# Two VectorE steps of an attention kernel become products with the identity on TensorE, and the order of all steps is new

## The chip, the cores and the metric

The kernel runs on the 8 cores of one Trainium2 chip. Each core has its own engines: TensorE (matrix products), VectorE, ScalarE, GpSimd (called POOL in the profile) and SyncE (which issues transfers). The metric is the time of one launch on the device in microseconds, that of the slowest core. The cores do not talk to each other; each computes 4 of the 32 samples.

## The reference, cut to what matters

Two layers, each an attention and an expert layer, on `x` of 32 x 56 x 128 with a context of 32 x 1500 x 128:

```python
x = x + L0_xattn(layernorm(x), ctx)        # gate * char2sub + (1 - gate) * sub2char
x = x + L0_ffn(layernorm(x))               # 8 experts, the top 2 weighted, and 2 shared
x = x + L1_xattn(ctx, ctx, layernorm(x))   # q + softmax(q k) v, with q = layernorm(x) @ wi
x = x + L1_ffn(layernorm(x))               # 8 experts of 176, the top 2, and a shared one of 352
```

In the first attention `char2sub` (c2s in the kernel) is the attention of x over the context, and `sub2char` (s2c) an attention of two picked context rows for each token over x. `gate` is a sigmoid of both. With the sigmoid written as a tanh, what is added to x is `s2c + 0.5 * (1 + tanh) * (c2s - s2c)`. In the second attention the output, `o1`, is `(q + attention) @ wi` and is added to x.

## The kernel before, in words

A core's 4 samples are 2 pairs, s = 0 and 1. A pair fills the 128 partitions (64 for each sample, 56 used). All data is f32; a product of f32 operands stands in the trace as two matmuls.

All work is cut into named steps, and one hand-kept table of words, `STEPS`, gives their order. Each engine's program runs through the whole table and executes its own part of each step, so the table sets the order on every engine at once, while semaphores let the engines run apart. A word is a kind with its indices, as `score:0,1,2` (layer 0, pair 1, chunk 2 of the context).

Every step whose product is read by another engine takes a bank of a ring of six PSUM banks (`ring`, `RING`), in the order of the table. `await_ring` makes TensorE wait until the bank's last content has been read, `ring_filled` tells the readers that it is filled, and `emptied(name)` is the semaphore by which a reader frees it. Banks 6 and 7 hold the sums over the context and the sums of the expert layers, one per pair.

The steps of an attention, for each pair, with their engines:

- `stats` and `norm`: layer norm on VectorE (L806 bn_stats, L809, L811 var, L821 or L823), with the power -0.5 on POOL (L460). `xnT`: transposed by TensorE (L484), copied by ScalarE (L708).
- `qk` or `qw`: x times the fused query weights (L490); `score`: three chunks of 500 keys (L499); `max`: VectorE reads a chunk with its maximum (L906); `top`; `exp`: ScalarE (L729); `turn` and `turnd`: transposes on TensorE (L484), copied by ScalarE or VectorE; `sum`: three chunks of products with the context's rows (L517); `avg`: VectorE divides (L945, L948); `on`: transposed, and copied to `onT` by ScalarE.
- In the first attention also: `kc`, `qs`, `vc`, `s2` (L490, the small attention of s2c), VectorE's steps on s2 (L856 to L860), `s2exp` on ScalarE, `s2mix` on VectorE (L866 to L874), `p2` (transpose of its result), `s2c`; `gate` (two products into one bank, L655 and L657, and a tanh on ScalarE, L750); `c2s` (L490, then L953 on VectorE) and `mix` (L960, L962), whose result is x.
- In the second: `o1` (L490), whose bank VectorE adds to x (L792).

The steps of an expert layer: `tile` (two products, of 224 columns for both pairs, or of 112 for one, a "half tile", L528), its activation on ScalarE (L762 as a tanh, L764), `hu` on VectorE (L1040 only for the tanh form, L1042), `lg`, `softmax`, `rank`, `gates`, `gt` for the router, `inner` and `innerd` (the gate spread over rows, L687, multiplied in by POOL or VectorE), `down` (L550), `add` (L1057).

`fuse` steps multiply weights with each other (`fuse:2`, wiT by wiT, serves the second attention). `warm` steps are products of ones whose result nobody reads.

The stretch from an attention's last sum to the first product on xnT of pair 1 is called a tail below: avg, on, gate, c2s, mix, stats, norm, xnT in the first, and avg, on, o1, stats, norm, xnT in the second. TensorE's order in it holds products of pair 0, which is ahead.

SyncE issues all loads of the context at the start, first `cols` (for the scores), then twelve of `rows` (L401, for the sums: pair, chunk and half), then weights.

## Time and profile before

| | |
|---|---|
| Time, median of 3 runs | 95.15 us (94.73 to 96.75) |
| The profiled execution | 94.86 us |
| Its span, slowest core (core 2) | 93.0 us |
| Spans of the cores | 92.1 to 93.0 us |
| Granted TensorE clock | 1.000 on all cores |
| TensorE busy | 84.8 us (91%) |
| VectorE busy | 55.2 us (59%) |
| ScalarE busy | 39.7 us (43%) |
| POOL busy | 15.8 us (17%) |

The span runs from the first to the last instruction of a core; the time of the execution is 1.9 us longer. "Busy" counts the time in which at least one instruction of the engine is under way; matmuls overlap, so their durations (0.27 us and more for one of 128 columns) are longer than the distance between them. The chain of waits is followed back from the last instruction, at each step to what released it.

### The profile page before, as it was taken

What the parts mean: (1) busy time and instruction counts of PE and PEld (TensorE: products, weight loads), DVE (VectorE), ACT (ScalarE), POOL (GpSimd) and SP (SyncE); (2) the same over time, 40 slices, a digit from 0 to 9 for tenths busy, and PEclk for the clock granted to TensorE, in tenths of its full rate; (3) what the DMA queues carried; (4) which work ended last, traced back from release to release, by engine and by line L of the source; (5) the groups of instructions that cost most, each with busy time, mean ns of one, the idle gap of its engine ahead of it and who ended that gap; (6) DMA issues with size and microseconds to landing.
All of it is one profiled execution on the core that took longest, in us unless ns stands there. A gap on an engine that the chain in (4) does not pass through costs nothing.

```text
span 93.0 us, 1994 instructions; the slowest of 8 cores (92.1 to 93.0 us)
## 1 busy us (share of the span) xinstructions
PE 84.8 (91%) x677; PEld 69.9 (75%) x677; DVE 55.2 (59%) x207; ACT 39.7 (43%) x108; POOL 15.8 (17%) x40
## 2 busy tenths in 40 slices
PE   5998779998999889999999988999979899999990
PEld 5997514627888678998999623598949699989980
DVE  0155056598419446689786694755837888667211
ACT  2203200937951042484741619785024395465100
POOL 7122030000000202000884020000012000037600
DMA  1989899999999999999820000000000000000001
GB/s 23 241 193 285 268 298 337 331 293 337 312 330 362 319 274 308 336 321 275 248 84 0 0 0 0 0 7 4 0 0 0 0 7 0 0 0 0 11 0 56
DMA packets 5354, 13.62 MB, mean 146 GB/s; under 512 B 512, under 2 KB 2816, under 8 KB 5088
## 3 DMA queue, kind: packets, MB, share of 16 engines
q1 hardware_dynamic: 5056, 12.57, 44.3%
q10 hardware_dynamic: 288, 0.92, 3.7%
q8 instruction: 6, 0.10, 0.5%
q14 instruction: 4, 0.03, 0.1%
HBM read 13.36 MB, written 0.13 MB: 145 GB/s over the span
## 4 chain that ended last, share of the span: by engine, by line
PE 72%; DMA 12%; DVE 7%; issue 3%; ACT 1%; SPq 1%; POOL 1%; DVEq 0%
PE ps L528 20%; PE ps L517 13%; DMA cols<-in_ctxT 12%; PE ps L550 12%; PE ps L484 8%; PE ps L490 7%; PE ps L499 7%; PE ps L687 2%; DVE prob L906 2%; ACT pT L708 1%; SPq L406 1%; DVE stats L806 1%; PE ps L657 1%; POOL rstd L460 1%; PE ps L655 0%
## 5 line engine op out<-in xcount | busy, mean ns | idle before, releaser
L528 PE MATMUL ps<-xnT,up 128*128 128x112 f32 (+2 forms) x132 | 21.6, 312 | 0.0
L528 PEld LDWEIGHTS ps<-xnT,up 128*128 128x128 f32 (+1 forms) x132 | 19.6, 189 | 0.2
L550 PE MATMUL ps<-down,hu 128*128 128x128 f32 (+1 forms) x96 | 13.6, 280 | 0.0
L517 PE MATMUL ps<-rows,pT 125*64 125x128 f32 (+1 forms) x192 | 12.0, 276 | 0.6 <-ACT pT L708 0.4
L499 PE MATMUL ps<-cols,qk 128*64 128x500 f32 x48 | 11.4, 595 | 1.0 <-DMA cols<-in_ctxT 0.6
L550 PEld LDWEIGHTS ps<-down,hu 128*128 128x128 f32 (+1 forms) x96 | 12.0, 191 | 0.2
L460 POOL TENSOR_TENSOR rstd<-var,minus_half 128x1 f32<-128x1 f32 x8 | 4.4, 551 | 45.2 <-DVE var L811 45.2
L475 POOL TENSOR_TENSOR hu<-hu,gate_rows 128x224 f32<-128x224 f32 (+1 forms) x16 | 8.6, 559 | 20.4 <-ACT gate_rows L708 20.2
L517 PEld LDWEIGHTS ps<-rows,pT 125*64 125x64 f32 (+1 forms) x192 | 10.4, 137 | 1.8 <-issue 1.5
L1042 DVE SCALAR_TENSOR_TENSOR hu<-sg,ps 128x112 f32<-128x112 f32 (+2 forms) x33 | 9.7, 318 | 1.9 <-ACT sg L764 1.4
L764 ACT ACTIVATE sg<-ps 128x224 f32<-128x224 f32 (+2 forms) x25 | 7.5, 319 | 5.3 <-PE ps L528 4.1
L559 PE MATMUL ps<-ones 128*128 128x128 f32 x44 | 8.2, 359 | 1.0 <-POOL masked L445 1.0
L559 PEld LDWEIGHTS ps<-ones 128*128 128x128 f32 x44 | 7.7, 269 | 1.0 <-POOL masked L445 1.0
L499 PEld LDWEIGHTS ps<-cols,qk 128*64 128x64 f32 x48 | 2.9, 136 | 6.6 <-issue 3.0
L484 PEld LDWEIGHTS ps<-first_w,prob 128*128 128x128 f32 x48 | 5.2, 140 | 2.1 <-issue 1.3
L484 PE MATMUL ps<-first_w,prob 128*128 128x128 f32 x48 | 6.7, 278 | 0.0
L906 DVE CUSTOM_DVE_ANT_0 prob<-ps,zeros 128x500 f32<-128x500 f32 x6 | 3.9, 678 | 3.9 <-PE ps L499 2.9
L708 ACT COPY gate_rows<-ps 128x224 f32<-128x224 f32 (+1 forms) x16 | 4.4, 307 | 2.5 <-PE ps L687 2.2
L708 ACT COPY pT<-ps 128x512 f32<-128x512 f32 x7 | 4.0, 586 | 3.2 <-PE ps L484 3.2
L906 DVE CUSTOM_DVE_ANT_0 prob<-ps,penalty 128x500 f32<-128x500 f32 x6 | 4.1, 679 | 1.8 <-PE ps L499 1.3
L1053 DVE TENSOR_TENSOR hu<-hu,ps 128x224 f32<-128x224 f32 (+2 forms) x11 | 3.8, 353 | 2.2 <-PE ps L687 2.1
L708 ACT COPY onT<-ps 128x128 f32<-128x128 f32 x4 | 1.1, 268 | 9.3 <-PE ps L484 9.3
(139 smaller groups left out, 108.0 us busy)
## 6 DMA issues: line engine op xcount, KB each, us to landing
rows<-in_ctx SPq DMA_DIRECT2D x12, 256.0 KB, 12.2
cols<-in_ctxT SPq DMA_DIRECT2D x6, 500.0 KB, 12.3
up<-in_up SPq DMA_DIRECT2D x1, 1760.0 KB, 23.1
up<-in_up SPq DMA_DIRECT2D x1, 1280.0 KB, 15.4
down<-in_down SPq DMA_DIRECT2D x1, 896.0 KB, 23.5
second_w<-in_second_w ACTq DMA_DIRECT2D x1, 770.0 KB, 8.6
down<-in_down SPq DMA_DIRECT2D x1, 640.0 KB, 17.0
spread<-in_spread SPq DMA_DIRECT2D x1, 336.0 KB, 22.7
```

What stands on the lines that cost most here:

```text
L475: pool.tensor_tensor(h, h, tokens(gate_rows[0:M, t, real_columns(sl)]), ALU.mult).then_inc(gated, 1)
L484: mm = pe.transpose(ring(name)[0:rows_out, k * n:(k + 1) * n], t, W["ident"][0:n, 0:n])
L490: mm = pe.matmul(ring(name)[:, first:first + n], lhs, rhs, start=True, stop=True)
L499: mm = pe.matmul(ring(name)[HALF * half:HALF * half + HALF, 0:CHUNK], qk[:, s * PAIR + HALF * half:s * PAIR + HALF * half + HALF], cols[:, ...
L517: mm = pe.matmul(bank[HALF * half:HALF * half + HALF, :], pT[real_rows(s), s, j, HALF * half:HALF * half + HALF], rows[real_rows(s), s, ha ...
L528: mm = pe.matmul(ring(name)[0:M, part * n:part * n + n], up[layer][:, part, t * 128:t * 128 + M], xs, start=True, stop=True)
L550: mm = pe.matmul(ps[:, SUM_BANKS[s], 0:D], hu[0:M, t, s, :], down[layer][0:M, t, :], start=first, stop=last)
L559: mm = pe.matmul(ring(name)[:, 0:128], ones[:, :], ones[:, :], start=True, stop=True)
L708: act.copy(out, ring(name)[0:out.shape[0], 0:out.shape[1]]).then_inc(emptied(name), 1)
L764: act.activation(out, z, ACT.Silu).then_inc(silu_done, 1)
L906: dve.tensor_tensor_reduce(chunk_of_prob(s, c), scores, less, 1.0, LOWEST, ALU.add, ALU.max, tops[:, s, c:c + 1]).then_inc(emptied(name), 1)
L1042: dve.scalar_tensor_tensor(out=hidden(M, t, sl), in0=tokens(silu), scalar=scale, in1=tokens(ring(name)[0:M, n:2 * n]), op0=ALU.mult, op1=A ...
```

## The change

- `s2c_less` (s2c minus a bias row) becomes `minus_s2c`, its negative. At c2s TensorE first multiplies the identity with it into the ring's bank, then adds the product of `onT` and `WvsT` to it. VectorE's subtraction (L953) is gone; the first step of mix reads the bank.
- At o1 TensorE first multiplies the identity with x into the bank, then adds `onT` by `wi`. VectorE's addition (L792) is gone; bn_stats of stats 3 reads the bank. ScalarE copies the bank to x, once `var_done` tells that VectorE has read it, and norm 3 waits for this copy (`x_copied`) and frees the bank.
- The table `STEPS` is new as a whole. It has the same steps in another order; the lists of expert tiles that are done whole or in halves hold the same number of each.

```diff
--- before.py
+++ after.py
@@ -62,31 +62,31 @@
...
 STEPS = """
-    stats:0,0 norm:0,0 stats:0,1 warm:0,12 fuse:0 xnT:0,0 warm:5,3 norm:0,1 qk:0 qb fuse:3 xnT:0,1 max:0,0,0 max:0,0,1
...
+    warm:0,12 warm:5,3 stats:0,0 fuse:0 stats:0,1 fuse:3 xnT:0,0 norm:0,1 norm:0,0 qk:0 qb xnT:0,1 warm:1,2 qk:1
...
@@ -277,7 +277,7 @@
         p2 = sb("p2", [128, PAIRS, PAIR])
         p2T = sb("p2T", [128, GT])
         base = sb("base", [128, PAIRS, D])
-        s2c_less = sb("s2c_less", [128, PAIRS, D])
+        minus_s2c = sb("minus_s2c", [128, PAIRS, D])
         gate = sb("gate", [128, PAIRS, D])
         diff = sb("diff", [128, PAIRS, D])
 
@@ -335,6 +335,7 @@
         lg_sub, lg_exp = sem("lg_sub"), sem("lg_exp")
         gates_done = sem("gates_done")
         silu_done = sem("silu_done")
+        x_copied = [sem(f"x_copied{s}") for s in range(PAIRS)]
         gated = sem("gated")
 
         y_done = [sem(f"y_done{s}") for s in range(PAIRS)]
@@ -658,9 +659,12 @@
                               ).then_inc(ring_filled, 1)
                 elif kind == "c2s":
                     s, = at
+                    await_ring(pe, name, copied=["s2c"])
+                    pe.matmul(ring(name)[:, 0:D], W["ident"], minus_s2c[:, s, :], start=True, stop=False)
                     pe.wait_ge(third_in, 16)
-                    await_ring(pe, name, copied=[f"on0,{s}"])
-                    products_of(name, [(0, D, onT[:, columns(span(s))], W["WvsT"])]).then_inc(ring_filled, 1)
+                    await_copy(pe, f"on0,{s}")
+                    pe.matmul(ring(name)[:, 0:D], onT[:, columns(span(s))], W["WvsT"], start=False, stop=True
+                              ).then_inc(ring_filled, 1)
                 elif kind == "lg":
 
                     layer, *pair = at
@@ -695,8 +699,12 @@
                 elif kind == "o1":
 
                     s, = at
-                    await_ring(pe, name, copied=[f"on1,{s}"])
-                    products_of(name, [(0, D, onT[:, columns(span(s))], W["wi"])]).then_inc(ring_filled, 1)
+                    await_ring(pe, name)
+                    pe.wait_ge(y_read[s], 1)
+                    pe.matmul(ring(name)[:, 0:D], W["ident"], x[:, s, :], start=True, stop=False)
+                    await_copy(pe, f"on1,{s}")
+                    pe.matmul(ring(name)[:, 0:D], onT[:, columns(span(s))], W["wi"], start=False, stop=True
+                              ).then_inc(ring_filled, 1)
 
         @block.scalar
         def _(act):
@@ -744,6 +752,10 @@
                     copy(name, pT[:, s, 4 * c:4 * c + 4, :].rearrange("p j t -> p (j t)"))
                 elif kind == "on":
                     copy(name, onT[:, columns(span(at[1]))])
+                elif kind == "o1":
+                    act.wait_ge(ring_filled, filled(name))
+                    act.wait_ge(var_done, due("stats", 3, at[0]))
+                    act.copy(x[:, at[0], :], ring(name)[:, 0:D]).then_inc(x_copied[at[0]], 1)
                 elif kind == "gate":
 
                     act.wait_ge(ring_filled, filled(name))
@@ -803,7 +815,9 @@
                     if n == 0:
                         wait_apart(x_loaded, 16)
                     for s in pairs_in(sl):
-                        ins = dve.bn_stats(stats[:, s, :], source[:, s, :])
+                        if n == 3:
+                            wait_filled(f"o1{s}")
+                        ins = dve.bn_stats(stats[:, s, :], ring(f"o1{s}")[:, 0:D] if n == 3 else source[:, s, :])
                     step(ins, wait_apart)
                     for s in pairs_in(sl):
                         ins = dve.bn_aggr(mv[:, s, :], stats[:, s, :])
@@ -817,6 +831,9 @@
                     else:
                         dve.wait_ge(rstd_done, due("stats", *at))
                     for s in pairs_in(sl):
+                        if n == 3:
+                            dve.wait_ge(x_copied[s], 1)
+                            dve.sem_inc(emptied(f"o1{s}"), 1)
                         if n == 2:
                             ins = dve.tensor_scalar(xn[:, s, :], source[:, s, :], mv[:, s, 0:1], None, ALU.subtract)
                         else:
@@ -879,7 +896,7 @@
                     wait_filled(name)
                     both = ring(name)[:, 0:PAIRS * D].rearrange("p (s e) -> p s e", s=PAIRS)
                     dve.tensor_tensor(base[:, :, :], x_in[:, :, :], both, ALU.add)
-                    dve.tensor_tensor(s2c_less[:, :, :], both, W["bv_s_row"].unsqueeze(1).to_broadcast([128, PAIRS, D]),
+                    dve.tensor_tensor(minus_s2c[:, :, :], W["bv_s_row"].unsqueeze(1).to_broadcast([128, PAIRS, D]), both,
                                       ALU.subtract).then_inc(emptied(name), 1)
                     await_copy(dve, name)
                 elif kind == "any":
@@ -947,22 +964,17 @@
                     else:
                         average = dve.tensor_scalar(on[:, s, :], sums, rtotal[:, s:s + 1], None, ALU.mult)
                     average.then_inc(on_done, 1)
-                elif kind == "c2s":
+                elif kind == "mix":
+
                     s, = at
+                    name = f"c2s{s}"
                     wait_filled(name)
-                    dve.tensor_tensor(diff[:, s, :], ring(name)[:, 0:D], s2c_less[:, s, :], ALU.subtract
-                                      ).then_inc(emptied(name), 1)
-                elif kind == "mix":
-
-                    s, = at
-                    await_copy(dve, f"c2s{s}")
                     await_copy(dve, f"gate{s}")
-                    step(dve.scalar_tensor_tensor(out=diff[:, s, :], in0=gate[:, s, :], scalar=1.0, in1=diff[:, s, :],
-                                                  op0=ALU.add, op1=ALU.mult))
+                    dve.scalar_tensor_tensor(out=diff[:, s, :], in0=gate[:, s, :], scalar=1.0, in1=ring(name)[:, 0:D],
+                                             op0=ALU.add, op1=ALU.mult).then_inc(emptied(name), 1)
+                    await_copy(dve, name)
                     step(dve.scalar_tensor_tensor(out=x[:, s, :], in0=diff[:, s, :], scalar=0.5, in1=base[:, s, :],
                                                   op0=ALU.mult, op1=ALU.add))
-                elif kind == "o1":
-                    add_to_x(name, at[0], x)
                 elif kind == "lg":
 
                     layer, *pair = at
```

Three places of the new order follow, each before and after (the line numbers of the later kernel are a little higher: L708 is L716, L729 L737, L735 L743, L484 L485, L490 L491, L499 L500, L528 L529).

ScalarE in the first attention, before: from qs (qsT) over the three exps of pair 0, s2exp (`s<-s`) and the copies of the turns (pT) and of p2 (p2T), with pair 1's exps between.

```order
L716 ACTIVATE qsT<-ps,first_w 128x512
L729 ACTIVATE prob,total<-prob,ntop 128x4x125 x3
L735 ACTIVATE s<-s 128x224
L708 COPY pT<-ps 128x512 x2
L729 ACTIVATE prob,total<-prob,ntop 128x4x125
L708 COPY pT<-ps 128x512
```

The same place after.

```order
L724 ACTIVATE qsT<-ps,first_w 128x512
L737 ACTIVATE prob,total<-prob,ntop 128x4x125
L743 ACTIVATE s<-s 128x224
L737 ACTIVATE prob,total<-prob,ntop 128x4x125 x2
L716 COPY pT<-ps 128x512 x2
L716 COPY p2T<-ps 128x256
L716 COPY pT<-ps 128x512
```

s2exp moved ahead of two of the exps of pair 0, and p2's copy ahead of the third turn's. On TensorE kc (`xnT,second_w 128x256`) moved from behind the six score matmuls of pair 0 to behind the first two, p2 from behind the first sum to ahead of the third turn, and the sum of pair 1 starts with its second chunk.

TensorE in the first tail, before: gate's second product, c2s, fuse2 (`third_w`), warm products (`ones`) and half tiles of pair 0, then xnT1,1 (`first_w,xn`) and lg.

```order
L657 MATMUL ps<-second_w,onT 128x128
L490 MATMUL ps<-third_w,onT 128x128
L490 MATMUL ps<-third_w 128x128
L559 MATMUL ps<-ones 128x128 x2
L528 MATMUL ps<-xnT,up 128x112 x4
L559 MATMUL ps<-ones 128x128 x5
L484 MATMUL ps<-first_w,xn 128x128
L528 MATMUL ps<-xnT,up 128x112 x2
L490 MATMUL ps<-third_w,xnT 128x8 x2
```

The same place after; `minus_s2c,first_w` is the identity product.

```order
L658 MATMUL ps<-second_w,onT 128x128
L663 MATMUL ps<-minus_s2c,first_w 128x128
L666 MATMUL ps<-third_w,onT 128x128
L560 MATMUL ps<-ones 128x128 x5
L529 MATMUL ps<-xnT,up 128x112 x4
L485 MATMUL ps<-first_w,xn 128x128
L491 MATMUL ps<-third_w 128x128
L529 MATMUL ps<-xnT,up 128x112 x2
L491 MATMUL ps<-third_w,xnT 128x8 x2
```

The identity product came in ahead of c2s, two warm products are gone from here, and fuse2 moved behind xnT1,1.

TensorE in the second tail, before: on (`first_w,on`), xnT3,0, o1, five half tiles of pair 0, xnT3,1 and lg.

```order
L484 MATMUL ps<-first_w,on 128x128
L484 MATMUL ps<-first_w,xn 128x128
L490 MATMUL ps<-third_w,onT 128x128
L528 MATMUL ps<-xnT,up 128x112 x2
L528 MATMUL ps<-xnT,up 96x112 x2
L528 MATMUL ps<-xnT,up 128x112 x6
L484 MATMUL ps<-first_w,xn 128x128
L490 MATMUL ps<-third_w,xnT 128x9 x2
```

The same place after; `x,first_w` is the identity product.

```order
L485 MATMUL ps<-first_w,on 128x128
L485 MATMUL ps<-first_w,xn 128x128
L704 MATMUL ps<-x,first_w 128x128
L706 MATMUL ps<-third_w,onT 128x128
L529 MATMUL ps<-xnT,up 128x112 x4
L529 MATMUL ps<-xnT,up 96x112 x2
L485 MATMUL ps<-first_w,xn 128x128
L529 MATMUL ps<-xnT,up 128x112 x2
L491 MATMUL ps<-third_w,xnT 128x9 x2
```

The identity product came in behind xnT3,0, and three half tiles stand ahead of xnT3,1 and one between it and lg, where five stood ahead of it.

## Rows read from the trace of the kernel before

**Rows 1.** Page, part 1: busy us, share of the span, instructions.

```profile
PE 84.8 (91%) x677; PEld 69.9 (75%) x677; DVE 55.2 (59%) x207; ACT 39.7 (43%) x108; POOL 15.8 (17%) x40
```

**Rows 2.** Busy time by stretch, with granted clock, DMA share, GB/s.

```profile
32.40:37.20 4.80, 4.15 (x33) 3.78 (x34) 2.58 (x10) 1.59 (x6) 0.55 (x1) 1.00 0.99 288
37.20:52.40 15.20, 15.17 (x113) 14.32 (x115) 11.70 (x46) 8.71 (x25) 4.95 (x9) 1.00 0.63 193
56.60:68.30 11.70, 11.66 (x135) 8.88 (x135) 6.97 (x23) 6.63 (x16) 0.55 (x1) 1.00 0.01 2
68.30:73.00 4.70, 3.68 (x26) 3.04 (x26) 3.10 (x13) 2.11 (x8) 0.55 (x1) 1.00 0.00 0
```

**Rows 3.** Chain of waits, whole span: start us, us, what.

```profile
18.22 2.67 PE ps L499 x12
...
28.93 2.07 PE ps L517 x32
31.00 0.24 issue
...
59.30 1.46 PE ps L484 x12
```

**Rows 4.** Loads of rows: durations ns, first and last start; landing us.

```profile
L401 SPq DMA_DIRECT2D rows<-in_ctx x12: 497/808/2527, 7.3 to 18.2; - x12
...
DMA to landing us min/median/max: 11.7/12.2/14.2
```

**Rows 5.** TensorE's timeline, 12 to 24 us; idle time before in brackets.

```profile
13.72 1.06 PE L499 MATMUL ps<-cols,qk 128*64 128x500 f32 x4 [0.60 <-DMA cols<-in_ctxT]
14.71 0.70 PE L490 MATMUL ps<-xnT,second_w 128*128 128x256 f32 x2
15.24 1.02 PE L490 MATMUL ps<-selT,second_w 128*128 128x512 f32 x2
...
22.72 1.09 PE L517 MATMUL ps<-rows,pT 125*64 125x128 f32 x16 [0.38 <-ACT pT L708]
```

**Rows 6.** VectorE's timeline, 17 to 24 us.

```profile
18.25 0.79 DVE L856 COPY s<-ps 64x224 f32<-64x224 f32 x2 [0.32 <-PE ps L490]
...
19.50 0.39 DVE L860 TENSOR_TENSOR s<-s,s2max 128x224 f32<-128x224 f32 x1
...
22.28 0.38 DVE L866 TENSOR_REDUCE s2sum<-s 128x4 f32<-128x224 f32 x1
...
23.53 0.56 DVE L874 TENSOR_TENSOR p<-s 64x112 f32<-64x112 f32 x2
```

**Rows 7.** Groups by line and shape: busy us, mean ns.

```profile
L729 ACT ACTIVATE prob<-prob,ntop 128x500 f32<-128x500 f32 x6 | 4.3, 716 | 0.0
...
L906 DVE CUSTOM_DVE_ANT_0 prob<-ps,zeros 128x500 f32<-128x500 f32 x6 | 3.9, 678 | 3.9 <-PE ps L499 2.9 <-issue 1.0
```

**Rows 8.** Chain of waits, first tail.

```profile
34.01 0.24 PE ps L490 x2
...
34.27 0.30 DVE diff L953
...
34.60 0.30 DVE diff L960
```

**Rows 9.** ScalarE's timeline, first tail.

```profile
34.05 0.28 ACT L750 ACTIVATE gate<-ps 128x128 f32<-128x128 f32 x1 [0.32 <-PE ps L657]
```

**Rows 10.** Chain of waits, second tail.

```profile
69.97 2.21 PE ps L528 x20
...
72.53 0.40 issue
```

**Rows 11.** VectorE's timeline, second tail.

```profile
70.00 0.29 DVE L792 TENSOR_TENSOR x<-x,ps 128x128 f32<-128x128 f32 x1 [1.01 <-PE ps L490]
70.33 0.29 DVE L806 BATCH_NORM_STATS2 stats<-x 128x6 f32<-128x128 f32 x1
...
71.80 0.35 DVE L823 TENSOR_SCALAR xn<-x,mv,rstd 128x128 f32<-128x128 f32 x1 [0.18 <-POOL rstd L460]
```

More of the change, by code:

```diff
@@ L64 @@
 STEPS = """
-    stats:0,0 norm:0,0 stats:0,1 warm:0,12 fuse:0 xnT:0,0 warm:5,3 norm:0,1 qk:0 qb fuse:3 xnT:0,1 max:0,0,0 max:0,0,1
-    qk:1 fuse:1 max:0,0,2 top:0,0 score:0,0,0 score:0,0,1 score:0,0,2 kc qs vc s2 max:0,1,1 exp:0,0,1 score:0,1,1
-    max:0,1,0 exp:0,0,0 exp:0,0,2 score:0,1,0 score:0,1,2 s2exp turn:0,0,1 turn:0,0,0 max:0,1,2 exp:0,1,0 turn:0,0,2
-    sum:0,0,0 exp:0,1,2 top:0,1 turn:0,1,0 s2mix p2 sum:0,0,1 sum:0,0,2 exp:0,1,1 avg:0,0 turn:0,1,2 on:0,0
-    turnd:0,1,1 s2c gate:0 c2s:0 sum:0,1,0 sum:0,1,1 rows mix:0 stats:1,0 sum:0,1,2 avg:0,1 on:0,1 norm:1,0 xnT:1,0
@@ new lines @@
+    max:0,0,0 score:0,0,0 kc max:0,0,1 fuse:1 score:0,0,1 max:0,0,2 top:0,0 score:0,0,2 qs vc s2 exp:0,0,2 score:0,1,0
+    score:0,1,1 s2exp exp:0,0,0 exp:0,0,1 turn:0,0,2 score:0,1,2 turn:0,0,0 p2 turn:0,0,1 max:0,1,0 s2mix max:0,1,2
+    exp:0,1,2 exp:0,1,1 max:0,1,1 sum:0,0,0 top:0,1 avg:0,0 s2c sum:0,0,1 sum:0,0,2 turnd:0,1,1 exp:0,1,0 rows on:0,0
+    turn:0,1,0 mix:0 gate:0 turn:0,1,2 c2s:0 sum:0,1,1 sum:0,1,0 sum:0,1,2 on:0,1 xnT:1,0 gate:1 c2s:1 stats:1,0
+    warm:7,5 avg:0,1 norm:1,0 mix:1 stats:1,1 tile:0,1,0 norm:1,1 tile:0,8,0 hu:0,1,0 xnT:1,1 hu:0,8,0 fuse:2
```

41 lines of the change are left out of this document (20 added, 21 removed).

## The prediction

> **What bounds the kernel now.** I began with the first part of the page: TensorE is busy for 84.8 of the slowest core's 93.0 us, VectorE for 55.2 [rows 1]. A share is only an average, so the table of stretches came next; it also shows the granted clock at 1.00 throughout [rows 2]. In the first expert layer (37.2 to 52.4 us) TensorE has 15.17 us of work in 15.20, in the second attention (56.6 to 68.3) 11.66 in 11.70. There only TensorE's own work counts. In the two "tails", in which an attention's sum becomes the normed input of the expert layer, it works for 4.15 of 4.80 us and 3.68 of 4.70: there a chain of small steps sets the pace. Last I read the chain of waits through the first attention [rows 3]. It runs through TensorE nearly without a gap, but ahead of the last piece of pair 1's sum stands a 0.24 us wait which no engine explains. The last load of rows is issued at 18.2 us and a load takes 11.7 to 14.2 us [rows 4], so it lands between 29.9 and 32.4: I take the wait at 31.0 for that landing.
>
> So an instruction taken from VectorE is worth something in the tails alone, and one given to TensorE costs its length wherever TensorE has no gap.
>
> **Part 1, the first attention up to the end of its sum.** By the new table kc's product stands ahead of the last score of pair 0, for which TensorE waits until 13.7 us. It was 0.53 us of work behind that score (14.71 to 15.24) [rows 5] and now lies in the wait: -0.53. The identity product for c2s of pair 0 comes in. Its shape is that of the 128x128 product at 34.01, 0.24 us [rows 8]: +0.24. Bounds for one identity product, since none is in the trace: nothing if it lies in a wait, 0.5 if adding into a begun bank exposes its drain (twice that row). I take the row.
> On ScalarE s2exp now stands ahead of two of the three exps of pair 0. With kc gone s2's product ends at 17.7 instead of 18.2 [rows 3]. VectorE's steps on it run from 18.25 to 19.89 before, 1.64 us [rows 6], so now until 19.4; s2exp (0.4, as the step of that size on VectorE) ends at 19.8, the next exp (0.72 [rows 7]) at 20.6. TensorE asks for it at 17.7 + 2.67 for three scores + 0.49 for one turn (1.46 for three) [rows 3] = 20.9. It is in time by 0.3 us. p2, moved ahead, is not: VectorE does a max (0.68 [rows 7]) and then s2mix, 1.81 us before (22.28 to 24.09) [rows 6], so until 22.0. TensorE has done its second turn at 21.4 and waits 0.6 us. The wait of 0.38 for pT [rows 5] goes. Sum on TensorE: -0.53 + 0.24 + 0.6 - 0.38 = -0.07; it comes to pair 1's sum at 28.9, as before [rows 3].
> There the loads stand. Twelve are issued from 7.3 to 18.2 us, one per 0.99 us, so the second chunk of pair 1 is complete with the tenth or eleventh [rows 4], issued at 16.2 to 17.2 us: by the median of 12.2 it lands at 28.4 to 29.4. Before, the sum began with chunk 0; now it begins with chunk 1 and may stand still for it, and then the 0.24 us saved at 31.0 is lost again, as all three pieces follow. Bounds for this part: -0.3 (loads early, p2 in time) and +0.6 (chunk 1 at 29.5). I take +0.1, nearest to the -0.07 that rows give.
>
> **Part 2, the first tail.** On VectorE the subtraction L953 (0.30) leaves the chain [rows 8]. But gate's product and then the identity product stand ahead of c2s's on TensorE, behind the wait for onT: c2s ends at 34.49 instead of 34.25. gate's tanh is done at 34.33 [rows 9], so the first mix step starts at 34.51 instead of 34.60: -0.09. It now reads PSUM. L953 reads PSUM and L960 SBUF alone, and both take 0.30 [rows 8]: no cost. fuse2 (0.24 by the same shape) stood in the tail's gap, with two warm products; the warm ones are moved to the start, fuse2 now stands behind xnT1,1, where TensorE is the bound: +0.24. Ahead of xnT1,1 the gap grows by some 0.5 us, unused. Sum +0.15, bounds -0.1 (fuse2 hides in the wait for xnT's copy) and +0.4 (the identity product at its upper bound).
> VectorE's page of the Trainium skill ("VectorE: DVE Perf Modes", the section on the TRN2 errata) has a larger fixed cost for an operand in PSUM than for one in SBUF, 120 against 58 cycles at 0.96 GHz, an estimate of 65 ns. By that, mix and bn_stats would cost 0.06 us more in each tail and the sum below would be 0.13 higher; the trace does not bear it out for this shape (the two rows above).
>
> **Part 3, the second attention.** o1 of pair 0 lies inside the stream of the sums, where TensorE has no gap and VectorE's addition was hidden [rows 2]. Its identity product has no cover: +0.24, bounds 0 and 0.5. The copy of x on ScalarE, which is busy for 6.63 of 11.70 us there, lies beside sums.
>
> **Part 4, the second tail.** VectorE's L792 starts at 70.00 and bn_stats at 70.33 [rows 11]. bn_stats now reads the bank itself: the chain is 0.33 shorter (none is in the trace that reads PSUM; I take the 0.29 of rows 11, and by L953 above not over 0.1 more). The identity product lies mostly in the wait for the copy of onT, +0.05. So norm3,1 stands 0.28 sooner after the sum's end. It also waits for the copy of x, which on ScalarE waits for var; a copy of that size is at most gate's 0.28 [rows 9], and POOL's power, which the norm waits for anyway, takes longer, from var to 71.80 [rows 11]: covered. What of the 0.28 arrives? Before, five half tiles (2.21) covered the chain, and then TensorE waited 0.40 for xnT's copy [rows 10]. Now three half tiles (1.33) stand ahead of xnT3,1 and one behind it. norm3,1 was done 2.18 after the tiles' start (69.97 to 72.15) [rows 10, 11], now 1.9: 0.6 idle. The 0.40 is now filled by a tile. Gaps of 0.6 against 0.40: +0.2, so the chain's gain is used up by it. Bounds -0.3 (all of it arrives) and +0.4. I take +0.17, since a bit of the longer gap overlaps the drain of the tiles.
>
> The expert layers hold the same tiles, inners and downs as before, in another order; TensorE has no gap there [rows 2]. I cost this at 0; the cover is VectorE's slack (11.70 busy in 15.20 us), and if that is gone a late hu, some 0.3 us, shows.
>
> **Sum.** 0.1 + 0.15 + 0.24 + 0.17 = +0.66 us. The profiled execution took 94.86 us (span 93.0 and 1.9 around it): 95.5. The median of the runs shown is 95.15, 0.3 above that execution, and the forecast stands 0.35 above the median. A measurement of this kernel tells about 2% from no change; this is below.
>
> **Rivals.**
> A: the chain's savings all arrive. For it: the tails have gaps [rows 2] and kc's 0.53 is real. Then -0.5 for part 1, -0.3 for part 2, 0.24, and -0.3 for part 4: 94.86 - 0.9 = 94.0. Against it: the identity product of part 2 lies on that very chain, and tiles were moved out of the cover.
> B: slower, through ScalarE's order in the first attention. If s2's steps end over 0.3 us later than reckoned, the exp behind s2exp comes late for its turn, and the other exp, pair 1's maxima and s2mix move with it. If TensorE gets no other work, up to the two exps displaced (1.4) arrive: 94.86 + 0.66 + 1.4 = 96.9. For it: three engines hand over in turn there. Against it: 3.2 us of scores and a turn are ready as cover.
> C: the longer gaps lower TensorE's clock. Before, it stayed at 1.00, the 2.4 GHz level, through tails with 0.65 and 1.02 us of gaps [rows 2]; the new ones are up to 0.5 longer. At 1.2 GHz the 4.15 us of products of one tail [rows 2] take twice as long: 94.86 + 0.66 + 4.15 = 99.7.
> The Trainium skill ("TensorE: Matmul & The Clock Gate", the section on HAM oscillation) has waits between bursts of products bring the clock down; no row here shows it, even where the gaps are longest, which is why C gets little.
>
> **Chances.** The forecast's case 0.70, A 0.15, B 0.12, C 0.03. The likeliest gives 95.5. The range goes down to 94.2, short of most of A, and up to 96.8, nearly all of B: about 2 in 10 lie outside. Faster by over 2% (under 93.2) needs more than A: 0.03. Slower by over 2% (over 97.0) is C and the far end of B: 0.07. Within: 0.90.
>
> **What would show it.** Right: kc's product ahead of 13.7 us; a wait of some 0.6 us for s2mix near 21.5; pair 1's sum ending within 0.3 us of its place before, just ahead of 32.4 on core 2; 0.24 us more TensorE work in the second attention; some 0.6 us idle ahead of xnT3,1. Wrong: the sum of pair 1 ending over 0.5 us sooner or later, a tail shorter by its full 0.3, gaps in the expert layers, or a granted clock under 1.00.

## The result, and the profile after

The changed kernel takes 96.7 us (median of 4 runs, 95.94 to 96.95); the kernel before took 94.73, 95.15, 96.75 and 102.99. The ratio is 1.016, with a 95% interval of 1.009 to 1.023: 1.6% slower, where 95.5 us and a change of 0.4% were forecast. Ratios and times of launches from here on leave out executions in which TensorE's clock fell on whole pairs of cores (the two longer ones of before are as long as such executions); the last section tells of those. The profiled execution took 96.95 us with a span of 95.1; before it was 94.86 with 93.0.

The page of the changed kernel, part 1, for [rows 1]:

```profile
PE 86.1 (91%) x685; PEld 70.3 (74%) x685; DVE 53.1 (56%) x202; ACT 40.1 (42%) x110; POOL 15.8 (17%) x40
```

TensorE has 8 matmuls more, the four identity products with two matmuls each; VectorE has 2.1 us less. The page is of core 5, and TensorE's 1.3 us more are partly that core's own: core 2 has 85.5 us, 0.7 more than before. The spans by core say that core 5 isn't like the others:

```profile
core 2: 93.3 us, clock 1.000
...
core 5: 95.1 us, clock 0.982
core 6: 93.4 us, clock 1.000
```

So I read core 2, and for what is typical the median of the eight cores, called the typical core. Core 2's stretches, cut at the same products as in [rows 2]: first tail, first expert layer, second attention, second tail.

```profile
31.61:36.32 4.71, 3.62 (x30) 3.27 (x29) 2.22 (x9) 1.32 (x5) 0.55 (x1) 1.00 0.97 260
36.32:52.00 15.68, 15.45 (x114) 14.37 (x114) 11.46 (x46) 8.65 (x26) 4.89 (x9) 1.00 0.62 195
56.31:68.23 11.92, 11.92 (x137) 9.14 (x137) 6.61 (x22) 6.83 (x17) 0.55 (x1) 1.00 0.01 2
68.23:72.70 4.47, 3.18 (x25) 2.72 (x24) 2.27 (x10) 1.51 (x7) 0.55 (x1) 1.00 0.00 0
```

The second attention is 0.22 us longer and still full. The first expert layer is no longer full: 15.45 of 15.68, and 0.5 us longer. Both tails have less TensorE work and more waiting.

From the starts of single products in the two traces I worked out how long each stretch takes, on each core, and took the median of the eight. Nearly all stretches agree on all cores to 0.01 us, so they can be compared between kernels; the exceptions have their extremes beside them. The last columns are runs told below: e2 has before's code and the new order, e1 the new code and before's order.

```
us                                   before             after              e2 (order)  e1 (code)
start -> end of s2's product         18.18              17.67              17.57       18.19
-> first product of pair 0's sum      4.58               5.04               5.04        4.58
-> end of pair 0's sum                3.80 (3.79-3.88)   3.75 (3.63-4.39)   3.63        3.80 (to 5.46)
-> start of pair 1's sum              2.34               2.55               2.33        3.38
-> end of pair 1's sum                2.84 (to 3.47)     2.84               2.84        2.84
-> xnT1,1 (first tail)                4.81               4.70               4.81        4.71
-> first score of 2nd attention      15.15              15.68              15.68       15.16
-> end of its last sum               15.98              16.24              16.01       16.21
-> xnT3,1 (second tail)               3.94               3.77               3.94        4.00
-> last down product                 18.41              18.84              18.84       18.41
typical core: end of last down       90.06              91.28              90.90       91.83
```

The typical core ends 1.22 us later; of the other 0.9 us in the span, most is core 5's own. The differences of the stretches add up to 1.05 us, as each row is a median of its own.

The front, core 2, TensorE. kc (`xnT,second_w`) is ahead of the last scores, and the wait for p2's input is there:

```profile
12.26 1.90 PE L500 MATMUL ps<-cols,qk 128*64 128x500 f32 x8
...
21.31 0.44 PE L485 MATMUL ps<-first_w,p 128*128 128x128 f32 x2 [0.18 <-DVE p L891]
...
22.44 1.09 PE L518 MATMUL ps<-rows,pT 125*64 125x128 f32 x16 [0.25 <-issue]
23.46 0.71 PE L491 MATMUL ps<-vc,p2T 128*128 128x128 f32 x4
24.10 2.12 PE L518 MATMUL ps<-rows,pT 125*64 125x128 f32 x32
```

The wait for pT of [rows 5] is gone, and that for p2 is 0.18 us and not the forecast 0.6. A wait "issue" of 0.25, one that the profile puts down to no engine, stands ahead of pair 0's sum. On core 0 two such waits stand inside it:

```profile
24.64 1.09 PE L518 MATMUL ps<-rows,pT 125*64 125x128 f32 x16 [0.22 <-issue]
25.98 1.09 PE L518 MATMUL ps<-rows,pT 125*64 125x128 f32 x16 [0.25 <-issue]
```

They are waits for the loads of rows: in this core's trace the fourth load lands at 24.55 and the sixth at 25.89 us, each 0.09 us ahead of the piece that needs it.

The first tail on VectorE and ScalarE, core 2, for [rows 8, 9]:

```profile
33.35 0.28 ACT L762 ACTIVATE gate<-ps 128x128 f32<-128x128 f32 x1 [0.32 <-PE ps L658]
...
33.80 0.29 DVE L973 SCALAR_TENSOR_TENSOR diff<-gate,ps 128x128 f32<-128x128 f32 x1 [1.46 <-PE ps L666]
34.12 0.29 DVE L976 SCALAR_TENSOR_TENSOR x<-diff,base 128x128 f32<-128x128 f32 x1
```

One VectorE step fewer, and the first one starts on TensorE's product, not on ScalarE's tanh, as reckoned. The end of the first expert layer on TensorE, core 2:

```profile
51.08 0.46 PE L491 MATMUL ps<-xnT,second_w 128*128 128x128 f32 x2
51.38 0.39 PE L551 MATMUL ps<-down,hu 128*128 128x128 f32 x2
52.00 1.48 PE L500 MATMUL ps<-cols,qk 128*64 128x500 f32 x6 [0.23 <-DVE qk L1076]
```

Between qw (`xnT,second_w`) and the score that needs VectorE's qk there stood two down steps before; now there is one, and TensorE waits.

The second tail, core 2, for [rows 10, 11]:

```profile
69.19 0.40 PE L704 MATMUL ps<-x,first_w 128*128 128x128 f32 x2
...
69.78 1.47 PE L529 MATMUL ps<-xnT,up 128*128 128x112 f32 x12
69.98 0.30 DVE L820 BATCH_NORM_STATS2 stats<-ps 128x6 f32<-128x128 f32 x1 [1.01 <-PE ps L706]
...
71.60 0.35 DVE L840 TENSOR_SCALAR xn<-x,mv,rstd 128x128 f32<-128x128 f32 x1 [0.81 <-POOL rstd L461]
...
72.00 0.33 PE L485 MATMUL ps<-first_w,xn 128*128 128x128 f32 x1 [0.75 <-DVE xn L840]
```

bn_stats reads the bank straight behind o1's product, the tiles end early, and TensorE stands still for 0.75 us ahead of xnT3,1.

### The profile page after: what moved, and what is told of

Its sections match the earlier page's. It is cut to its first block and busy times, and to the rows that moved or that the text cites. A ratio compares the mean times of both kernels' runs of the same rounds, so it can differ in the third digit from the quotient of the medians.

```text
span 95.1 us, 2010 instructions; the slowest of 8 cores (93.3 to 95.1 us)
## 1 busy us (share of the span) xinstructions
PE 86.1 (91%) x685; PEld 70.3 (74%) x685; DVE 53.1 (56%) x202; ACT 40.1 (42%) x110; POOL 15.8 (17%) x40
## 5 line engine op out<-in xcount | busy, mean ns | idle before, releaser
L529 PE MATMUL ps<-xnT,up 128*128 128x112 f32 (+2 forms) x132 | 21.8, 311 | 0.0
L529 PEld LDWEIGHTS ps<-xnT,up 128*128 128x128 f32 (+1 forms) x132 | 19.7, 189 | 0.2
L500 PE MATMUL ps<-cols,qk 128*64 128x500 f32 x48 | 12.1, 624 | 1.4 <-DMA cols<-in_ctxT 0.8
L560 PE MATMUL ps<-ones 128*128 128x128 f32 x44 | 6.9, 320 | 1.0 <-POOL masked L446 1.0
L485 PEld LDWEIGHTS ps<-first_w,prob 128*128 128x128 f32 x48 | 5.3, 140 | 2.7 <-ACT prob L737 1.6
L560 PEld LDWEIGHTS ps<-ones 128*128 128x128 f32 x44 | 6.5, 234 | 1.0 <-POOL masked L446 1.0
L500 PEld LDWEIGHTS ps<-cols,qk 128*64 128x64 f32 x48 | 2.9, 136 | 5.7 <-issue 3.5
L485 PE MATMUL ps<-first_w,prob 128*128 128x128 f32 x48 | 7.0, 278 | 0.0
L716 ACT COPY gate_rows<-ps 128x224 f32<-128x224 f32 (+1 forms) x16 | 4.5, 305 | 2.7 <-PE ps L691 2.6
L716 ACT COPY xnT<-ps 128x128 f32<-128x128 f32 x8 | 2.1, 266 | 7.8 <-PE ps L485 5.6
L691 PE MATMUL ps<-gatesT,spread 96*128 96x224 bf16 (+2 forms) x27 | 4.9, 243 | 0.0
```

Of the source, the lines that this page charges most:

```text
L485: mm = pe.transpose(ring(name)[0:rows_out, k * n:(k + 1) * n], t, W["ident"][0:n, 0:n])
L500: mm = pe.matmul(ring(name)[HALF * half:HALF * half + HALF, 0:CHUNK], qk[:, s * PAIR + HALF * half:s * PAIR + HALF * half + HALF], cols[:, ...
L529: mm = pe.matmul(ring(name)[0:M, part * n:part * n + n], up[layer][:, part, t * 128:t * 128 + M], xs, start=True, stop=True)
L560: mm = pe.matmul(ring(name)[:, 0:128], ones[:, :], ones[:, :], start=True, stop=True)
L691: pe.matmul(ring(name)[0:M, 0:width(sl)], spread[layer][:, t, 0:M], real(gatesT[:, columns(sl)]), start=True, stop=True).then_inc(ring_fil ...
L716: act.copy(out, ring(name)[0:out.shape[0], 0:out.shape[1]]).then_inc(emptied(name), 1)
```

## The experiments

My first theory: the new order is where the time goes, in the first expert layer and in the last, while the code's part is small. The rival: the code costs it, by its identity products and the new waits.

**e1, e2, e3: order and code apart.** e1 is the changed code with the table of before. e2 is the code of before with the new table, except that VectorE's subtraction in c2s has to come ahead of mix and behind the steps it would hold up:

```diff
-on:0,0 turn:0,1,0 mix:0 gate:0 turn:0,1,2 c2s:0
+on:0,0 turn:0,1,0 gate:0 turn:0,1,2 c2s:0 mix:0
...
-gate:1 c2s:1 stats:1,0 warm:7,5 avg:0,1 norm:1,0 mix:1
+gate:1 stats:1,0 avg:0,1 norm:1,0 c2s:1 warm:7,5 mix:1
```

e3 is the changed code with before's table as far as the end of the first sums, and the new one from there.

> The changed code (products with the identity) under the table of before. Theory: most of the 1.2 us by which the typical core became longer comes from the new order, so here the span of the typical core is 0.1 to 0.4 us above before: +0.22 for each identity product where TensorE has no gap (c2s of pair 0, o1 of pair 0), -0.1 in the first tail, -0.3 to 0 in the second. Rival (the identity products are the cost): it stays at the changed kernel, 1.2 us above before.

> The code of before (subtraction and addition on VectorE) under the new table, with mix of pair 0 behind c2s of pair 0 and the stats and norm of pair 0 ahead of c2s of pair 1 on VectorE, as that code needs. Theory: the new order costs 0.8 to 1.0 us of the typical core's 1.2, so 0.8 to 1.0 above before. Rival (identity products): as before, within 0.3 us.

> The changed kernel with the table of before up to the end of the first attention's sums (warm products, kc, s2exp, p2 and the order of the sums as before), the new table from there. Theory: the end of pair 1's sum comes 0.1 to 0.3 us sooner on the typical core than in the changed kernel, at 31.8 to 32.0, since waits for the loads of rows are covered again; and no core shows a granted clock under 1.00, which with the new front happened on one core of eight for 1.5 us. The time falls by 0.3 to 1.0 us against the changed kernel. Rival (the front is bound by the loads in either order): the sum ends at 32.0 to 32.1 as in the changed kernel.

e1 took 96.11 and 97.45 us, e2 96.11 (median, ratio 1.012, 1.004 to 1.019), e3 96.90 (1.019, 1.009 to 1.029); before, beside them, took 94.79 and 95.31. By the table of stretches the order alone costs 0.84 us on the typical core, as I expected: 0.53 in the first expert layer and 0.43 behind xnT3,1, while it gives 0.16 back up to the end of the first sums. The 0.43 isn't the last expert layer's own: two half tiles (0.44 us each) moved behind xnT3,1 and fill the wait of 0.40 there, an estimate of 0.48. But the code isn't cheap in the old order, against what I expected of e1: its typical core is 1.77 us behind. The stretch between the two first sums is 3.38 us there, for 2.34, and TensorE's timeline shows why (e1, core 0):

```profile
28.27 0.39 PE L658 MATMUL ps<-second_w,onT 128*128 128x128 f32 x2
29.20 0.49 PE L663 MATMUL ps<-minus_s2c,first_w 128*128 128x128 f32 x2 [0.55 <-DVE minus_s2c L899]
29.53 0.39 PE L666 MATMUL ps<-third_w,onT 128*128 128x128 f32 x2
```

The identity product makes TensorE wait for a VectorE result that before only VectorE read. The new order computes s2c sooner and covers that. e3 has the same wait, 0.55 us, and 3.38 us too, so it gained nothing on the changed kernel, where I had expected 0.3 to 1.0 us.

**e4: two of the moves undone.** fuse:2 back ahead of xnT1,1, and one down step moved from ahead of xnT:2,0 to behind qw:0, so that the score has its cover again.

```diff
-warm:7,5 avg:0,1
+fuse:2 warm:7,5 avg:0,1
...
-xnT:1,1 hu:0,8,0 fuse:2
+xnT:1,1 hu:0,8,0
...
-down:0,6,1 xnT:2,0
+xnT:2,0
...
-qw:0
+qw:0 down:0,6,1
```

> The changed kernel with fuse2 back in the first tail's gap and one down moved from ahead of xnT2,0 to behind qw of pair 0. Theory: 0.24 us from fuse2 and 0.28 from the wait for qk ahead of the first score of the second attention go, so from xnT1,1 to that score it takes 15.15 us instead of 15.68, as before. Rival (VectorE or POOL is late in the new order of tiles): it stays over 15.5.

96.23 us (1.012, 1.003 to 1.020). The last down product ahead of the score takes 0.28 us to the next one, not 0.51, and from xnT1,1 to lg it is 0.73 us again for 0.83: fuse2 costs 0.10 there, not its own 0.24, as it lies in the wait for xnT's copy. But the whole stretch only fell from 15.68 to 15.53, where I had expected 15.15: of the 0.33 us that went at these two places 0.18 came back at others. So the two moves that I could name bring under a third of the 0.53.

**e5: s2c sooner, in the old order.** e1 with one word moved.

```diff
-sum:0,0,1 sum:0,0,2 exp:0,1,1 avg:0,0 turn:0,1,2 on:0,0 turnd:0,1,1 s2c gate:0 c2s:0
+sum:0,0,1 s2c sum:0,0,2 exp:0,1,1 avg:0,0 turn:0,1,2 on:0,0 turnd:0,1,1 gate:0 c2s:0
```

> The changed kernel's code with the table of before, as in the run with the old order, but with one word moved: s2c stands ahead of the third piece of pair 0's sum instead of behind it. Theory (the identity product of c2s waits for VectorE's minus_s2c, and the old table computes that too late): the stretch from the end of pair 0's sum to the start of pair 1's, 3.37 us in the run with the old order, falls to about 2.55 as in the changed kernel, and the wait of 0.55 us for minus_s2c is gone; the whole kernel is then 0.5 to 0.8 us shorter than with the old order. Rival (the new table helped there by another of its moves, kc, p2 or norm): the stretch stays at 3.2 us or more.

The stretch is 2.30 us and the wait is gone, so e1's 1.04 us there are s2c's place. But s2c's four matmuls now lie inside pair 0's sum (4.59 us for 3.80), so that from one sum's start to the other's e5 takes 6.89 us, e1 7.18, before 6.14: of the hoped-for 0.8, 0.3 came. The new order does better (6.19 at least). The launches of e5 to e8 decide nothing: before has a single one to compare beside them (95.62 us), e5 has none, e6 one (95.36), e7 three (96.37 to 96.88), e8 two (96.26 and 96.70).

**e6: o1 alone.** Before's code and table, and only o1's part of the diff.

> The kernel before, with the code of o1 alone changed (identity product of x, statistics from the bank, copy of x by ScalarE); the table and all of c2s and mix are before's. Theory: the second attention, from its first score to the end of the last sum, gains 0.24 us (15.98 to 16.2), the tail from there to xnT3,1 loses 0.2 to 0.3 (3.94 to 3.7), and up to the end of pair 1's first sum nothing moves; the whole is within 0.2 us of before. Rival (the copy of x on ScalarE or the wait of the norm for it costs more than the step taken away): the tail is not shorter, 3.9 us or more, and the whole is 0.3 us or more longer.

The second attention takes 16.20 us (+0.22, one identity product, as expected), but the tail 4.00 us, not 3.7: the expected gain isn't there, and it is 0.06 longer instead, as the rival had it. The identity product and the copy of x bring nothing in that order; e8 has the same tail and shows why:

**e8: second tail and last layer in the old order.** The changed kernel, from behind the last sum with before's words.

> The changed kernel, with the words from behind the last sum of the second attention to the end (tail and expert layer) in the order of before. Theory (the new order takes the tiles out of the cover ahead of xnT3,1 and gives the tail's gain back in the expert layer): the stretch from the end of the last sum to the last down product, 22.60 us in the changed kernel and 22.34 before, falls to about 22.15, as the chain's 0.3 us is saved and nothing is lost. Rival (the gain is lost in the code, in five tiles that are longer than the shorter chain): the tail to xnT3,1 stays at 3.9 us and the whole stretch at 22.3 or more.

```profile
69.77 2.37 PE L529 MATMUL ps<-xnT,up 128*128 128x112 f32 x20
72.22 0.33 PE L485 MATMUL ps<-first_w,xn 128*128 128x128 f32 x1
72.95 0.25 PE L491 MATMUL ps<-third_w,xnT 128*128 128x9 f32 x1 [0.40 <-issue]
```

(core 0.) The five half tiles end at 72.14, so they alone keep xnT3,1 from starting sooner, and a shorter chain gives nothing. Nor is the chain shorter at its end. VectorE and ScalarE on the same core:

```profile
70.63 0.15 DVE L825 TENSOR_SCALAR var<-mv 128x1 f32<-128x1 f32 x1
71.33 0.27 DVE L1052 SCALAR_TENSOR_TENSOR sg<-sg,ps 128x112 f32<-128x112 f32 x1 [0.55 <-ACT sg L774]
...
71.83 0.34 DVE L840 TENSOR_SCALAR xn<-x,mv,rstd 128x128 f32<-128x128 f32 x1
```

```profile
70.87 0.27 ACT L758 COPY x<-ps 128x128 f32<-128x128 f32 x1 [1.23 <-PE ps L529]
71.03 0.96 ACT L774 ACTIVATE sg<-ps 128x112 f32<-128x112 f32 x4
```

POOL's power is done at 71.41, 0.36 sooner than before, but the norm starts at 71.83, as late as before [rows 11]. In this order it stands behind a half tile's two steps on VectorE, these wait for ScalarE's activation, and that stands behind the copy of x; before, ScalarE's first activation started at 70.49. So the norm ends at 72.17, 0.03 behind the tiles, and xnT3,1 starts after it. The copy, which the prediction called covered, takes the chain's whole gain here. The whole stretch is 22.44 us, after 22.60, before 22.35: the rival was right on the tail, and the new order loses 0.16 against the old one.

**e7 and e9: the first expert layer's order.** e7 has before's words from behind xnT:1,1 to qw:1; e9 has them from behind pair 1's first sum, so with the first tail's too.

> The changed kernel, with the words of the first expert layer and of the first scores of the second attention (from behind xnT:0,1,1 up to qw:1) in the order of before; all else is after's. Theory (the order of the expert layer costs 0.5 us, by VectorE's lateness in many small places): the stretch from xnT1,1 to the first score of the second attention falls from 15.68 to 15.2 us, and the kernel is 0.4 to 0.5 us shorter. Rival (the stretch is longer because of what comes before it, the two VectorE steps and loads that reach into it): it stays at 15.5 us or more.

> The changed kernel, with the words from behind pair 1's first sum up to qw:1 (first tail, first expert layer, first scores) in the order of before; fuse:2 and the warm products are then back ahead of xnT1,1. Theory (the 0.52 us between xnT1,1 and the second attention are the order's: fuse2, the wait for qk, and many small handovers; the 0.81 us stand-still of the last splice was a shortage of banks that the splice made itself): the stretch from xnT1,1 to the first score is 15.16 us again, with no stand-still over 0.3 us, and the typical core ends 0.5 us before the changed kernel's. Rival (the time is lost by what the new front hands over to this layer): 15.5 us or more.

e7 came out at 15.98 us, against the theory, with a stand-still that neither kernel has (core 0):

```profile
38.80 0.54 PE L529 MATMUL ps<-xnT,up 128*128 128x224 f32 x2
40.16 1.19 PE L529 MATMUL ps<-xnT,up 128*128 128x224 f32 x5 [0.81 <-issue]
```

It is the splice's own, so e7 tells nothing of the two orders. e9 has fuse2 and a tile back in the tail, and takes 15.16 us, as before, with its tail still 4.70: all 0.53 us are the order's. Its typical core ends 0.54 us ahead of the changed kernel's, and its median is 95.67 us (1.004, 1.001 to 1.008, for the changed kernel's 1.016).

**e10, e11, e12, e13: which part of the order is worth something.** e10 is the changed code with the new order up to the end of pair 1's first sum alone; e11 the same with the code of before; e12 the code and order of before with the new order behind the last sum alone; e13 is e11 and e12 together.

> The changed kernel's code, the new order up to the end of pair 1's first sum, and the order of before from there to the end. Theory (each stretch keeps its own price): xnT1,1 to first score 15.16, second attention 16.20, last sum to last down product 22.41; from the end of s2 to the end 72.6 us at least, 0.7 less than the changed kernel's 73.3, and 0.2 to 0.3 us over before's on the typical core: no difference from before that can be measured. Rival (stretches are not independent, loads decide): over 0.6 us more than before on the typical core.

> The kernel before, its code unchanged, with the new order up to the end of pair 1's first sum alone (kc sooner, s2exp, p2 and s2c sooner, sum of pair 1 from its second chunk). Theory: s2 ends 0.5 us sooner, the way from there to pair 0's sum is 0.46 longer, and the way from pair 0's sum to pair 1's 0.16 shorter: the typical core ends 0.2 us before the kernel before, the best of all, unless a load of rows binds. Rival (the loads bind, so that nothing from the front arrives): same as before or up to 0.4 us longer, with pair 0's sum stretched beyond 3.63 us.

> The kernel before, its code unchanged, with the new order from behind the last sum to the end alone. Theory (order costs 0.43 us there without the code): from the end of the last sum to the last down product 22.77 us for 22.34. And on the clock: before and every kernel with its order of the last expert layer show, in some executions, a pair of cores with a mean granted clock of 0.966, fallen in that layer; if the order of that layer brings it on, none of these executions shows such a pair, while before's in the same call do. Rival: the pairs at 0.966 come as often as with before.

> The kernel before, its code unchanged (no identity products), with the new order at both ends: up to the end of pair 1's first sum, and from behind the last sum to the end; between them before's. Theory (stretches keep their prices: the front gives 0.2 us, the end costs 0.43 on every core, but keeps TensorE's clock): the typical core ends 0.2 us after before's, the median of undisturbed executions is the same as before's, and no execution has a pair of cores at 0.966. Rival (the clock of the last layer follows from something else): such pairs come in a third or more of the executions, as in the run with the new front alone.

e10: 15.15, 16.20 and 22.43 us as expected, ratio 1.002 (0.998 to 1.006), but the typical core ends 0.90 us after before's, as pair 0's sum takes 4.14 us there: the rival's case. e11: ratio 0.996 (0.993 to 0.999), the only one under 1, though its typical core in the profile isn't ahead of before's (90.34 for 90.06, with a sum up to 4.15). e12: 22.77 us for 22.35 and ratio 1.001 (0.998 to 1.004). e13: the stretches of both (3.63, 2.33, 22.77), but the typical core at 90.53, 0.5 us after before's for the 0.2 expected; it took 95.33 to 96.44 us in five executions, where before took 95.22 and 95.28 beside it.

**e14, e15: the loads.** The changed kernel, and e13, with one load issued later by SyncE:

```diff
-            sp.dma_start(third_w[:, :], d["third_w"]).then_inc(third_in, 16)
             load_rows(sp, 0, 0)
             load_rows(sp, 0, 1)
             load_rows(sp, 0, 2)
+            sp.dma_start(third_w[:, :], d["third_w"]).then_inc(third_in, 16)
```

> The changed kernel, with one load moved in SyncE's queue: third_w (236.5 KB, some 0.7 us of the queue's traffic at 340 GB/s) is issued behind the rows of pair 0 instead of ahead of them. Theory (the missing part of the first stretch is waits for the rows of pair 0: the sum of pair 0 takes 3.63 us on a core whose rows are there, but 3.75 on the typical one and up to 4.39): that sum takes 3.63 to 3.65 on the typical core and at most 3.9 on any; the typical core ends 0.1 to 0.2 us sooner, the slowest 0.3 to 0.7, so 96.2 us or less where the changed kernel had 96.7. Rival (the waits are something else's, as of the copy that turns the probabilities): the median of that sum stays at 3.75 or more.

> The kernel before, its code unchanged, with the new order at both ends and third_w loaded behind the rows of pair 0. Theory: as the run with both ends new, with pair 0's sum at 3.63 us on all cores and so 0.2 us sooner on the typical core: 95.0 us, and no pair of cores at 0.966. Rival: third_w comes late for c2s, and the way from pair 0's sum to pair 1's grows by what the sum gains.

e14: pair 0's sum takes 3.63 us on the typical core (3.75 in the changed kernel) and up to 4.13; the typical core ends at 91.13 for 91.28, and the median is 96.09 us, as expected (96.2 or less). The changed kernel didn't run beside it, so this difference in the launches is no proof. e15: 3.63 us on all eight cores, the typical core at 90.29. So the waits "issue" in that sum were the rows, as the landings say too. e15's launches didn't come to the expected 95.0: its five executions took 95.46 to 97.88 us and don't beat before's 95.22 and 95.28. In its profile the slowest core is one whose clock fell at the start.

## Why the prediction was wrong

It forecast a difference too small to be measured; there is a small but sure loss, whose interval (0.9 to 2.3%) excludes no change. On a core +0.66 us was forecast, and +1.22 came. The launch, 96.7 us, lies at the upper end of the range. By the rows of the table of stretches 1.05 us are there, 0.39 more than forecast, and 0.29 of these are in the first expert layer.

**The step that failed** is "The expert layers hold the same tiles, inners and downs as before, in another order; TensorE has no gap there [rows 2]. I cost this at 0". The first layer alone takes 0.53 us more, where the sum had only part 2's 0.24 for fuse2; fuse2 costs 0.10 there (e4). e9 shows that the order makes all of the 0.53, and with the old order there the launch is 0.4% over before's and not 1.6%. So the gaps in the expert layers, which the prediction named as a sign of being wrong, are there.

By the issue distances, the times from one product's start to the next one's (core 2, against core 3 before), the 0.53 divides so. Down products take 0.57 us more: 0.30 of it is the wait for qk, as the distance behind the last of them was 0.21 and is 0.51 now. In the rest, six of them are followed after 0.16 to 0.18 us instead of 0.11, for three before. The inner products (bf16, unlike the rest of the data) take 1.05 us in all for 0.80. The two products of gt take 0.11 for 0.34. fuse2's two take 0.23, but the half tiles and lg beside it 0.28 less. On the wait for qk, I had looked at VectorE's slack over the whole layer, where the question was how much TensorE has queued between qw and the score. The other parts have no single wait. That the new order puts downs behind bf16 products more often fits them, but I didn't test it alone, so this part stays open.

**Part 1** (+0.1): the pieces came out as -0.51 (kc), +0.46 up to the sum, and for the sum and the way to the next one +0.06 at the least, so 0.01 in all on an undisturbed core, for -0.07 by the steps. The wait for p2 was 0.18, not 0.6: TensorE's second turn ends 4.0 us behind s2's product (core 2), not the 3.7 reckoned. The identity product costs two issue distances of 0.11, so 0.22 for the 0.24 taken. The wait at 31.0 was rightly read as a load's: the last load of rows lands at 31.14 on core 2 before, and the last piece starts at 31.23. But I let the loads bind pair 1's sum alone. They bind pair 0's, by up to 0.76 us (4.39 less 3.63). Its second and third pieces come 0.2 us sooner in the new order, but the waits aren't the new order's alone: e1 and e6, with before's order there, have sums of up to 5.46 and 5.36 us for 3.80. Pair 1's sum ends 0.29 later on the typical core, within the 0.3 I named. The step says nothing of what e1 showed, the wait for minus_s2c: I had costed the identity product's length and not its operand, and the new order happened to hide it. That was luck.

**Part 2** (+0.15): the tail is 0.11 shorter for 0.09 forecast. mix reads PSUM in 0.29 us, as its SBUF neighbour does (L973 and L976 above), so no cost there; the larger fixed cost of PSUM that the Trainium skill states ("VectorE: DVE Perf Modes", the TRN2 errata) doesn't show at this shape.

**Part 3** (+0.24): 0.26 in the changed kernel, 0.22 with o1 alone (e6).

**Part 4** (+0.17): -0.17 in the tail and +0.43 behind it, together +0.26. The order alone costs 0.42 (e12), and the code, in the new order, gives 0.17 back (e2 against the changed kernel). norm3,1 was to stand 0.28 sooner and stands 0.17 sooner: it starts 0.17 us behind POOL's power (71.43 to 71.60), for 0.03 before. The wait for the copy and the step that frees the bank are new there, and no run separates them; the sum had them at nothing. The idle time ahead of xnT3,1 is 0.75 for 0.6. That the chain's gain is used up by the moved tiles was right. With five tiles in the old order, tiles and norm end within 0.03 us of each other (72.18 and 72.15 before), so neither alone would have brought anything.

**Rivals.** A falls: the tails bring 0.11 and 0.17 us, but part 1 comes out at +0.1 for A's -0.5, and behind the second tail 0.43 is lost again. B didn't happen: no wait for ScalarE stands ahead of the turns. What C names happened, in another place: in the profiled execution core 5 lost its clock ahead of the first scores and not in a tail, and its s2 product ends 1.7 us behind the typical core's, which makes it the slowest. Windows of core 5, then its timeline:

```profile
8.00:10.00 2.00, 1.41 (x9) 1.15 (x9) 1.18 (x7) 0.38 (x2) 0.00 (x0) 1.00 1.02 281
10.00:12.00 2.00, 1.56 (x4) 0.20 (x4) 0.17 (x1) 0.00 (x0) 0.00 (x0) 0.67 0.96 288
12.00:14.00 2.00, 2.00 (x9) 1.73 (x8) 1.17 (x3) 0.00 (x0) 0.00 (x0) 0.50 0.94 318
```

```profile
7.48 0.33 PE L485 MATMUL ps<-first_w,xn 128*128 128x128 f32 x1 [0.73 <-DVE xn L840]
8.25 0.46 PE L491 MATMUL ps<-xnT,fused 128*128 128x128 f32 x2 [0.45 <-ACT xnT L716]
...
10.44 1.72 PE L500 MATMUL ps<-cols,qk 128*64 128x500 f32 x4 [0.77 <-DMA cols<-in_ctxT]
```

Three gaps of 0.45 to 0.77 us stand ahead of the fall to 0.50, which is the 1.2 GHz level; core 2, at 1.00, has one of 0.45. So on core 5 the trace agrees with the Trainium skill ("TensorE: Matmul & The Clock Gate", HAM oscillation) that waits between bursts bring the clock down. Not all such waits do: core 4, with 0.45 and 1.15 us at the same place, stayed at 1.00. It isn't the change's doing alone: cores with the mean of 0.982 that goes with this also occur in 15 of 60 executions of the kernel before.

## What to carry to other kernels

Where an engine is full, a re-ordering is not free just because its work is the same: look at each product that needs another engine's result, and count what is queued between the two. Moving a step from VectorE to TensorE pays only where VectorE's chain, and not the work put beside it, ends last; here it was so in the first tail, for 0.1 us, and in the second for 0.17 once tiles had been moved away, against 0.22 for each identity product in a full stretch. A step that takes the moved one's place on a third engine (here the copy of x) delays what stands behind it in that engine's order, even where the step itself is covered. And an operand that another engine used to read becomes a new wait: price the operand's time of arrival as well as the product (0.55 us in e1).

## What the runs showed of the hardware

**A pair of cores loses its clock in the last expert layer, or doesn't, by the order of the steps behind the last sum.** In 105 executions of kernels with before's order there (before itself, e1, e5, e6, e8, e10, e11) 55 show one or more pairs of neighbouring cores at a mean granted clock of about 0.966. In 61 executions with the new order there (after, e2, e3, e4, e7, e9, e12 to e15) none does. e12 changes nothing but that: 0 of 12, beside before's 13 of 35. Core 6 of e5, with its windows:

```profile
76.00:78.00 2.00, 2.00 (x16) 2.00 (x14) 1.93 (x9) 1.53 (x6) 0.00 (x0) 1.00 0.00 0
78.00:80.00 2.00, 2.00 (x13) 1.96 (x11) 1.51 (x8) 0.68 (x4) 0.00 (x0) 0.86 0.00 0
80.00:82.00 2.00, 2.00 (x15) 1.97 (x14) 0.79 (x4) 0.92 (x3) 0.00 (x0) 0.81 0.00 0
...
88.00:90.00 2.00, 2.00 (x17) 2.00 (x17) 0.53 (x2) 0.00 (x0) 1.20 (x2) 0.81 0.01 4
```

The clock falls with TensorE busy all the time and stays at 0.81 in every window from 80 us to the end, which is neither the full level nor the half one; cores 4 and 5 of the same die stay at 1.00. From the last sum's end to the last down product core 6 takes about 2.3 us more than core 0. So the new order costs 0.43 us there on every core, and in such executions saves about 2. Over all executions, those with a fallen clock too, the median was 95.46 us for e12 (12) and 95.95 for before (35) beside it. Why the order matters I can't say: e12 tells that it does, not which of its words. Both kinds also show rarer, deeper falls, to means under 0.94 (13 of 105 and 8 of 61), and by these the order makes no difference.

**Products of another shape break the stream.** Issue distances of 128x128 products are 0.11 us, but 0.20 from or to the sums' products, which use 64 columns of the array (`125*64`). In e5, s2c's four products between two pieces of the sum make it 0.79 us longer (4.59 for 3.80), where four distances of 0.11 are 0.44; the two changes of shape are 0.2 of the rest. That is why e5 brought 0.3 and not 0.8: the stretch behind the sum fell by 1.08.
